# Second layer norm of a patch-embedding, circulant-attention and soft-expert tower folded into the products behind it

### What is the reference?

```python
def _layernorm(x, axis=-1, eps=1e-05):
    m = jnp.mean(x, axis=axis, keepdims=True)
    v = jnp.var(x, axis=axis, keepdims=True)
    return (x - m) / jnp.sqrt(v + eps)

# tokens: x (64, 224, 224, 3), patches of 16 -> 196 tokens of 768, W (768, 192), b
h = patches(x) @ W + b

# attention on _layernorm(h): 12 heads, a circulant mix per head
z_star = softmax(einsum('bnc,ch->bhn', x, W_A), axis=-1)
roll = z_star[:, :, (pos[None, :] - pos[:, None]) % N] / N
out = einsum('bhij,bhjd->bhid', roll, V(x @ W_V)) ... @ W_proj + b_proj
h = h + out

# experts on X = _layernorm(h): 8 experts of 4 slots, hidden 24
Xn = X * (1.0 / (sqrt(square(X).sum(-1)) + 1e-6))
sp = l2_normalize(slot_params, axis=1) * scale
logits = einsum('bmd,dnp->bmnp', Xn, sp)
D = softmax(logits, axis=1)                      # over tokens
C = softmax(logits.reshape(b, m, n * p), axis=2) # over slots
X_tilde = einsum('bmd,bmnp->bnpd', Xn, D)
H = gelu(einsum('bnpd,ndh->bnph', X_tilde, W_down) + b_down)
Y_tilde = einsum('bnph,nhd->bnpd', H, W_up) + b_up
h = h + einsum('bnpd,bmnp->bmd', Y_tilde, C)
```

### Which lines change?

- The unit-length, mean-free `xn` is no longer made. `turn_units` transposes `h1` itself; the slots are made mean-free once (`slot_means`, `center_slots`), so that their product with `h1` needs only the token's scale. The scale comes in at `logits_scaled` and `dispatch_scaled`; the mean comes out through one more column of `h1` in `slot_inputs` and the subtraction in `slots_normed`.
- Logits are made per image with tokens on the partitions and 32 slots as columns; they are turned for the softmax over tokens, where before they were made with slots on the partitions and turned for the softmax over slots.
- The square roots are ScalarE `Sqrt` activations on the variance, with a table load before them and another before `Exp`; GpSimd takes the subtraction and the normalization of the softmax over slots.
- The expert biases are two products of their own (`up_biases`). For images 1, 3, 5 and 7 TensorE brings `h1` into PSUM (`carry`) and ScalarE copies the output; VectorE adds the other four.
- Turned units and logits stand between the inverses and projections; 28 filler products stay of 97.

```diff
-ACT_UNITS = 5
 DVE_CROSS = (0, 4)
+ACT_OUT = (1, 3, 5, 7)
...
-        h1 = sb("h1", [HALF, IMAGES, 2, DIM])
+        h1 = sb("h1", [HALF, IMAGES, 2, DIM + 2])
...
-        Y = (V[0], V[1], I, J)
+        Y = (V[0], I, V[1], J, V[0], A[0], V[1], A[1])
...
+        def scale_of(g):
+            return scale2[:, span(FFN[g]), :].rearrange("p b c -> p c b").unsqueeze(3).to_broadcast(
+                [HALF, 2, len(FFN[g]), SLOTS])
+        def added_by(n):
+            return sum(m not in ACT_OUT for m in range(n + 1))
+        def spread(v, k):
+            return v.unsqueeze(2).to_broadcast([HALF, k, SLOTS])
...
-                sp.wait_ge(s_o, n + 1)
-                sp.dma_start(out_v[:, n, :, :], h1[:, n, :, :]).then_inc(s_stored, 16)
+                if n in ACT_OUT:
+                    sp.wait_ge(s_o_act, ACT_OUT.index(n) + 1)
+                else:
+                    sp.wait_ge(s_o, added_by(n))
+                sp.dma_start(out_v[:, n, :, :], h1[:, n, :, 0:DIM]).then_inc(s_stored, 16)
...
-            def roots(p):
...
+            def combine_sub(g):
+                pool.wait_ge(s_cmax, g + 1)
+                k = 2 * len(FFN[g])
+                nc.gpsimd.tensor_tensor(c_s[g][:, 0:k, :], lg[g][:, :, :, :].rearrange("p c b s -> p (c b) s"),
+                                        spread(c_m[g][:, 0, 0:k], k), ALU.subtract).then_inc(s_csub, 1)
+            def combine_norm(g):
+                pool.wait_ge(s_crec, g + 1)
+                k = 2 * len(FFN[g])
+                nc.gpsimd.tensor_tensor(c_n[g][:, 0:k, :], c_e[g][:, 0:k, :], spread(c_m[g][:, 2, 0:k], k),
+                                        ALU.mult).then_inc(s_cn, 1)
             def value_weights_low():
...
+            def bias_blocks():
+                pool.wait_ge(s_pack, 16)
+                for i in range(2):
+                    last = nc.gpsimd.tensor_scalar(one_blk[:, i, :, :],
+                                                   mask[:, i, :].unsqueeze(1).to_broadcast([128, QI, SLOTS]), one, None,
+                                                   ALU.mult)
+                last.then_inc(s_oneblk, 1)
...
+            nc.gpsimd.memset(ln_eps[:, :], LN_EPS)
+            nc.gpsimd.memset(mean_of[:, :], 1.0 / DIM)
...
+            bias_blocks()
...
-            roots(0)
             crossed(7)
-            roots(1)
-            roots(2)
-            roots(3)
-            roots(4)
-            roots(5)
+            combine_sub(0)
+            combine_sub(1)
+            combine_norm(0)
+            combine_norm(1)
...
-            def unit(n):
...
+            def roots(p):
+                if p == 0:
+                    act.wait_ge(s_fill, 3)
+                act.wait_ge(s_mv2, p + 1)
+                im = span(NORMS2[p])
+                var = h1[:, im, :, DIM + 1]
+                nc.scalar.activation(root[:, 0, im, :], var, ACT.Sqrt, scale=float(DIM))
+                nc.scalar.activation(root[:, 1, im, :], var, ACT.Sqrt, bias=ln_eps[0:HALF, :]).then_inc(s_root, 1)
             def spectra_high(n):
...
-            def turned_units(n):
...
+            def turned(n):
                 act.wait_ge(s_xt, n + 1)
-                if n >= QI:
-                    act.wait_ge(s_lp, 1)
-                nc.scalar.copy(xn_t[n % QI][:, :, :], halves_of(turn_bank(n), CH, TOK)).then_inc(s_xnt, 1)
-            def logits_out(g):
...
+                after(act, s_lp, n - QI + 1)
+                nc.scalar.copy(h1_t[n % QI][:, :, :], halves_of(turn_bank(n), CH, TOK)).then_inc(s_h1t, 1)
...
-                nc.scalar.activation(d_e[g][0:m, :], lg[g][0:m, :], ACT.Exp, bias=d_m[g][0:m, 0:1],
+                nc.scalar.activation(d_e[g][0:m, :], F[g][0][0:m, 0:TOK], ACT.Exp, bias=d_m[g][0:m, 0:1],
                                      accum_out=d_m[g][0:m, 1:2]).then_inc(s_dexp, 1)
-            def dispatch_out(g):
...
+            def output(n):
+                act.wait_ge(s_Y, n + 1)
+                nc.scalar.copy(h1[:, n, :, 0:DIM], halves_of(Y[n], HALF, DIM)).then_inc(s_o_act, 1)
...
+            load_table(ACT.Sqrt, 1)
             mixed_sine(2)
             mixed_sine(3)
+            turned(0)
             mixed_sine(4)
+            turned(1)
+            roots(0)
             mixed_sine(5)
+            turned(2)
             mixed_sine(6)
-            unit(0)
+            turned(3)
+            roots(1)
             mixed_sine(7)
-            unit(1)
-            unit(2)
-            turned_units(0)
-            turned_units(1)
-            unit(3)
-            unit(4)
-            turned_units(2)
-            turned_units(3)
-            logits_out(0)
-            turned_units(4)
-            turned_units(5)
+            turned(4)
+            roots(2)
+            turned(5)
+            roots(3)
+            turned(6)
+            roots(4)
+            turned(7)
+            roots(5)
+            load_table(ACT.Exp, 2)
             dispatch_exp(0)
-            turned_units(6)
-            turned_units(7)
             combine_exp(0)
-            dispatch_out(0)
-            logits_out(1)
+            slots_out(0)
             dispatch_exp(1)
-            slots_out(0)
-            dispatch_out(1)
             combine_exp(1)
-            load_table(ACT.Gelu, 1)
+            load_table(ACT.Gelu, 3)
             gelu(0)
...
             combine_out(1)
+            gelu(1)
             y_out(0)
-            gelu(1)
+            output(1)
+            output(3)
             y_out(1)
+            output(5)
+            output(7)
...
             def stats2(n):
...
                 for c in range(2):
-                    last = nc.vector.bn_stats(st2[:, n, c, :], h1[:, n, c, :])
+                    last = nc.vector.bn_stats(st2[:, n, c, :], h1[:, n, c, 0:DIM])
                 last.then_inc(s_st2, 1)
             def moments2(p):
...
                     for c in range(2):
-                        last = nc.vector.bn_aggr(mv2[:, n, c, :], st2[:, n, c, :])
+                        last = nc.vector.bn_aggr(h1[:, n, c, DIM:DIM + 2], st2[:, n, c, :])
                 last.then_inc(s_mv2, 1)
-                dve.wait_ge(s_mv2, p + 1)
-                im = span(NORMS2[p])
-                nc.vector.tensor_scalar(root_in[:, 0, im, :], mv2[:, im, :, 1], float(DIM), None, ALU.mult)
-                nc.vector.tensor_scalar(root_in[:, 1, im, :], mv2[:, im, :, 1], LN_EPS, None,
-                                        ALU.add).then_inc(s_root_in, 1)
             def unit_scale(p):
...
                 nc.vector.reciprocal(scale2[:, im, :], norm2[:, im, :]).then_inc(s_s2, 1)
-                if NORMS2[p][-1] < ACT_UNITS:
-                    dve.wait_ge(s_s2, p + 1)
-                    nc.vector.scalar_tensor_tensor(shift2[:, im, :], mv2[:, im, :, 0], -1.0, scale2[:, im, :], ALU.mult,
-                                                   ALU.mult).then_inc(s_shift2, 1)
-            def unit(n):
...
+            def logits_scaled(g):
+                dve.wait_ge(s_lp, FFN[g][-1] + 1)
+                dve.wait_ge(s_s2, norm_of(NORMS2, FFN[g][-1]) + 1)
+                k = 2 * len(FFN[g])
+                l_t = V[g][0:HALF, 0:k * SLOTS].rearrange("p (c b s) -> p c b s", c=2, s=SLOTS)
+                nc.vector.tensor_tensor(lg[g][:, :, :, :], l_t, scale_of(g), ALU.mult).then_inc(s_lg, 1)
             def slot_max(g):
-                dve.wait_ge(s_lg, g + 1)
+                dve.wait_ge(s_lt, g + 1)
                 m = 32 * len(FFN[g])
-                nc.vector.tensor_reduce(d_m[g][0:m, 0:1], lg[g][0:m, :], AX.X, ALU.max,
+                nc.vector.tensor_reduce(d_m[g][0:m, 0:1], F[g][0][0:m, 0:TOK], AX.X, ALU.max,
                                         negate=True).then_inc(s_dmax, 1)
+            def dispatch_scaled(g):
+                dve.wait_ge(s_dp, g + 1)
+                m = 32 * len(FFN[g])
+                d_p = F[g][0][0:HALF, 0:2 * m].rearrange("p (c b s) -> p c b s", c=2, s=SLOTS)
+                nc.vector.tensor_tensor(d_t[g][:, :, :].rearrange("p c (b s) -> p c b s", s=SLOTS), d_p, scale_of(g),
+                                        ALU.mult).then_inc(s_dt, 1)
             def slot_recip(g):
...
                 dve.wait_ge(s_xsp, g + 1)
-                nc.vector.tensor_scalar(xs[g][0:m, :], F[g][1][0:m, 0:DIM], d_m[g][0:m, 2:3], None,
-                                        ALU.mult).then_inc(s_xsn, 1)
-            def spread(v, k):
-                return v.unsqueeze(2).to_broadcast([HALF, k, SLOTS])
-            def combine_sub(g):
...
+                nc.vector.tensor_scalar(xs[g][0:m, :], F[g][1][0:m, 0:DIM], F[g][1][0:m, DIM:DIM + 1],
+                                        d_m[g][0:m, 2:3], ALU.subtract, ALU.mult).then_inc(s_xsn, 1)
+            def combine_max(g):
                 k = 2 * len(FFN[g])
-                dve.wait_ge(s_lt, g + 1)
-                l_t = F[g][1][0:HALF, 0:k * SLOTS].rearrange("p (k s) -> p k s", s=SLOTS)
-                nc.vector.tensor_reduce(c_m[g][:, 0, 0:k], l_t, AX.X, ALU.max).then_inc(s_cmax, 1)
```

(235 more changed lines are left out.)

24 lines of the change are left out of this document (2 added, 22 removed).

### What did one profiled run look like?

The page is one execution under the profiler, slowest core; times in us unless marked ns, Lnnn a source line. Parts: engine busy times, 40 slices in busy tenths (PEclk is TensorE's granted clock), DMA queues, the critical chain, the costliest instruction groups (busy, mean ns, idle before and its releaser), DMA issues.

```text
span 107.2 us, 2457 instructions; the slowest of 8 cores (102.3 to 107.2 us)
## 1 busy us (share of the span) xinstructions
PE 92.8 (87%) x937; PEld 87.0 (81%) x937; DVE 71.8 (67%) x221; ACT 48.2 (45%) x118; POOL 47.2 (44%) x54
## 2 busy tenths in 40 slices
PE   5803999999969579999999997999999999999850
PEld 5703999998969579999899887988999989888620
DVE  0005968897785694055636798899999996952880
ACT  5005844843861903804855512211119948495100
POOL 4000003498796383355340997488993740000000
PEclk9995579999999966999999999999999999999999
DMA  1798989996910000000000000000000000000185
GB/s 35 149 187 252 265 312 300 251 246 161 353 42 26 8 0 0 3 6 0 0 0 6 0 0 0 0 3 0 0 6 3 0 6 0 0 6 0 44 247 159
DMA packets 4893, 8.24 MB, mean 77 GB/s; under 512 B 463, under 2 KB 4016, under 8 KB 4882
## 3 DMA queue, kind: packets, MB, share of 16 engines
q1 hardware_dynamic: 4738, 7.99, 25.9%
q10 hardware_dynamic: 144, 0.10, 0.9%
HBM read 6.89 MB, written 1.20 MB: 75 GB/s over the span
## 4 chain that ended last, share of the span: by engine, by line
PE 46%; DMA 22%; issue 9%; POOL 8%; DVE 8%; ACT 3%; DVEq 0%; SPq 0%; POOLq 0%
PE bank L1025 42%; DMA x_raw<-in_x 22%; POOL u_spec L410 4%; PE bank L1173 3%; DVE x_lo L691 2%; ACT xln L482 2%; DVE h L862 2%; POOL sumdif L394 1%; POOL v_cross L405 1%; POOL sumdif L395 1%; DVE z_n L741 1%; PE bank L1192 1%; DVE h L699 1%; DVE st L706 1%; ACT x_hi L476 0%
## 5 line engine op out<-in xcount | busy, mean ns | idle before, releaser
L1025 PE MATMUL bank<-w_tok_hi,x_hi 128*98 128x192 f32 x96 | 25.6, 266 | 5.3 <-DVE x_lo L691 5.0
L1025 PE MATMUL bank<-w_tok_lo,x_hi 128*98 128x192 f32 x96 | 25.3, 263 | 0.0
L1025 PE MATMUL bank<-w_tok_hi,x_lo 128*98 128x192 f32 x96 | 25.2, 263 | 0.0
L1025 PEld LDWEIGHTS bank<-w_tok_hi,x_hi 128*98 128x98 f32 x96 | 16.9, 176 | 5.7 <-DVE w_tok_lo L868 5.3
L1025 PEld LDWEIGHTS bank<-w_tok_lo,x_hi 128*98 128x98 f32 x96 | 16.9, 176 | 0.0
L1025 PEld LDWEIGHTS bank<-w_tok_hi,x_lo 128*98 128x98 f32 x96 | 16.8, 175 | 0.0
L386 POOL TENSOR_TENSOR rstd<-var,neg_halves 98x2 f32<-98x2 f32 (+1 forms) x7 | 8.1, 1161 | 18.2 <-issue 16.0
L1025 PE MATMUL bank<-w_tok_hi 128*98 128x192 f32 x97 | 14.1, 269 | 0.0
L1025 PE MATMUL bank<-w_p,mix 96*98 96x192 f32 (+1 forms) x64 | 11.9, 328 | 0.1
L410 POOL TENSOR_TENSOR u_spec<-v_own,v_cross 98x384 f32<-98x384 f32 x8 | 8.7, 1090 | 7.3 <-DVE v_own L751 6.0
L1025 PEld LDWEIGHTS bank<-w_tok_hi 128*98 128x98 f32 x97 | 10.5, 164 | 0.6 <-issue 0.6
(11 more groups left out here) (112 smaller groups left out, 203.5 us busy)
## 6 DMA issues: line engine op xcount, KB each, us to landing
x_raw<-in_x SPq DMA_DIRECT2D x5, 588.0 KB, 11.9
x_raw<-in_x SPq DMA_DIRECT2D x9, 196.0 KB, 8.0
out<-h SPq DMA_DIRECT2D x8, 147.0 KB
w_tok<-in_w_tok SPq DMA_DIRECT2D x3, 192.0 KB, 8.2
pack<-in_pack SPq DMA_DIRECT2D x1, 514.0 KB, 10.7
pack<-in_pack SPq DMA_DIRECT2D x1, 375.2 KB
pack<-in_pack SPq DMA_DIRECT2D x1, 162.0 KB, 9.6
w_vz<-in_w_vz SPq DMA_DIRECT2D x1, 153.0 KB, 9.7
```

The source lines that it names most:

```text
L1025: return nc.tensor.matmul(dst, lhsT, rhs, start=start, stop=stop)
```

### How long did it take before?

| | |
|---|---|
| time, median of 3 (lowest to highest) | 107.35 us (106.43 to 107.78) |
| the profiled execution: time from first to last instruction of its slowest core, 7 (all cores) | 107.2 us (102.3 to 107.2) |
| PE, PEld busy | 87%, 81% |
| DVE, ACT, POOL busy | 67%, 45%, 44% |
| DVE busy in 70-75, 75-80, 80-85, 85-90 us | 4.93, 4.77, 4.69, 4.72 us of 5 |
| PE busy in 70-75, then 75-95, then 95-100 us | 4.63 of 5, 20.00 of 20, 4.72 of 5 |
| logits, 32 matmul instructions (`bank<-xn_t,slots_n`) | 1.8 us |
| fillers, 97 matmul instructions (`bank<-w_tok_hi`) | 14.1 us |
| roots on POOL, 6 | 8.1 us, 1353 ns each |
| one slot maximum, one combine maximum on DVE | 358 ns, 416 ns |
| unit pass of ACT (half an image), of DVE | 540 ns, 372 ns |

### What did the forecast say?

The end is set by TensorE's program order with the chain softmax, slot inputs, experts, outputs. TensorE's added and removed work cancel, late parts lose 1.5 us and win 1.4: 107.5 us, between 104.3 and 110.3.

### Did it help?

The kernel now needs 12.2% more time.

The changed kernel takes 120.56 us (119.39 to 127.53) against 107.35 us (106.43 to 107.78): ratio 1.1217, 95% interval 1.1141 to 1.1292. It is 12% slower and outside the forecast range. A time is the median of all executions, while a ratio leaves out those in which the cores of one die ran slower than the rest, where enough others remain, so the two need not agree.

What follows compares the result with a forecast made beforehand.

Steps and rivals of the forecast that it cites:

- Fillers and new work cancel on TensorE: TensorE: 69 removed fillers (6.2 us) against logits (3 to 4 us) and carries, biases (4 us); nothing gained or lost.
- Image loop: Between project 3 and the end of project 7: 3 us added, 2.1 given back; project 7 ends 1 us later.
- First exponential: Behind the last image's square roots and a 1.3 us table load; begins near 89.5 us instead of 88.95.
- Order of slot norm and second exponential: Slot maximum 1 precedes slots normed 0 (0.8 us), and dispatch exponential 1 waits for slots out 0.
- Output tail: Outputs at the end: four on two engines take 1 us where five took 2.43, less the carries just before.
- The strongest way to the other side: Faster: logits and carries fit wholly where fillers stood, every tail link shortened, 104.3 us; chance 0.28.

### Why was the prediction wrong?

The prediction was 107.5 us, between 104.3 and 110.3, with the likeliest outcome within 2%. The kernel took 120.56 us against 107.35, ratio 1.1217 (1.1141 to 1.1292).

**Main cause.** The new program makes TensorE wait 2.8 us for the first dispatch exponential, ahead of the first turn (transposition) of dispatch weights, and again 1.5 and 0.9 us behind it. With 69 of its 97 filler products gone nothing fills these waits, and its granted clock went from 1.00 to 0.50 (2.4 to 1.2 GHz) for most of the expert stage. From the second turn of the head scores, which the cores reach 60 to 65 us in, to the end the kernel is 12.8 us longer. With 43 fillers put into these three gaps alone the clock stayed at 1.00 there, and 4.5 us of it were gone (116.23 us, ratio 1.0789). It is the largest single part, not all. The others, each undone by itself on top of the fillers: the roots on ScalarE 2.5 us; the outputs split over two engines, with their carries, 2.5 us; the order of slot norm and second exponential 1.0 us. These add up to 10.5 of 12.8 us. The last two were not undone together, and the last 2.3 us were not isolated; if the parts add up, they lie behind the first turn of dispatch weights, since ahead of it nothing is left (24.89 us against 24.99 before).

**Fillers and new work cancel on TensorE: the step that failed.** The prediction weighed 6.2 us of removed fillers against added work and found "nothing gained or lost". That is a sum of busy time. The new work went largely into the image loop, while the waits of the expert stage were made longer and lost their fillers; what that did to the clock cost 4.5 us and stood in the sum at nothing. Nowhere did the forecast ask what the clock would do; it was read at 1.00 before and taken as given. The profile before could have warned: it had hardly any wait of TensorE from 65 us to the end of the stage, so any new gap was a new state. How fragile the level is the runs show: with only the 2.8 us gap filled the clock fell behind the 1.5 and 0.9 us waits (117.55 us). Taking fillers out alone does far less. The kernel before without its 62 late fillers had only waits of up to 0.83 us and took 108.71 us, ratio 1.0123 (1.0000 to 1.0245). Even there the clock fell on three of eight cores of the profiled execution; these took 2.0 to 2.9 us longer from the second turn of dispatch weights to the last output, while the other five were 0.8 us faster than before. So the clock's part of the 12% needs both, the longer waits and the missing fillers. The Trainium skill, on the page "TensorE: Matmul & The Clock Gate", section "HAM oscillation — how this bites in real kernels", describes a kernel whose waits for DMA between groups of matmuls send the clock back to half rate. This trace agrees, though its waits are for ScalarE and VectorE: eight logits instructions take 0.80 us ahead of the gap and 1.43 us behind it.

**Image loop: right in kind, too small.** The projection of the last image was to end 1 us later. The turn behind it started 22.30 us behind the second turn of the head scores, against 19.46: 2.8 us later. The logits took 0.63 us for eight instructions, 0.08 each, and had been put at 0.04 to 0.07. From the second turn of the head scores on, the loop gained 40 logits instructions and four turns of 0.34 us and lost 19 fillers of about 0.1 us, which gives 2.7 us; at 0.04 to 0.07 us for a logits instruction the same count gives 1.1 to 2.3, so 1 us was low even by the forecast's own price. Yet this delay cost nothing by itself. With roots and outputs undone and the logits still in the loop, the first turn of dispatch weights came 24.89 us behind the second turn of the head scores, against 24.99 before: what was done early had not to be done later.

**First exponential: the step was named, and its size missed.** It was to start 0.5 us later than before; it started 3.6 us later, measured from the same turn (27.56 against 23.96 us). The chain ran through the last turned copy, two roots, a 1.28 us table load and 0.2 us of its first activation; giving the roots back to GpSimd took 1.8 us out at this place and 0.7 us ahead of it, together 2.5. The saved GpSimd `pow` (1353 ns each) had stood beside other work, the table load stood in front of what everybody waits for. ScalarE had been idle for 1.75 us just ahead of the last turned copy, so roots and load might have gone there; that was not tried. The forecast had the load but assumed saved VectorE work would pay for it. The Trainium skill, page "ScalarE: Activation LUTs", section "Table sets: the hidden batching unit", advises to batch activations by set because exp and sqrt lie in different sets; this trace agrees, with two loads of 1.28 us each for going to the roots and back. The same page, section "What ACT_TABLE_LOAD costs", gives about 2.66 us for a switch; here the first dispatch exponential began 1.41 us after the load did, and the measurement decides.

**Order of slot norm and second exponential: right, and larger.** VectorE took the maxima of the second group ahead of norming the slot inputs of the first, and ScalarE copied the turned slot inputs ahead of the second exponential. This was put at 0.8 us. Undone alone (with the roots on GpSimd), the time between the two turns of dispatch weights fell from 5.91 to 4.32 us, 1.6 us, of which the stretch to the last output took 0.6 back.

**Output tail: wrong sign.** Two engines were to save about 1.4 us, less the carries. They cost 2.5: with carries and split undone, 0.7 us ahead of the first turn of dispatch weights, 0.9 between the second and the last output, and 0.9 between the last output and the end. The copy of `y` for the second group stood behind two outputs on ScalarE, and TensorE waited 1.19 us for it. The last four outputs then end within 0.5 us of each other (113.67 to 114.14), and the stores behind them end 4.2 us later, against 3.0 us where one engine released them one by one, 0.5 us apart. That their bunching is the reason is not shown: with the gaps filled and the same bunching the eight cores took from 3.9 to 5.6 us.

**The strongest way to the other side** (logits and carries wholly where fillers stood, every link of the tail shortened, 104.3 us) did not come: the new work did not lie where the fillers had, and the tail grew longer.

### What carries over to other kernels?

Fillers are not a cost to be summed against work: for each one taken out, ask what wait it covered, and whether the granted clock lives through that wait bare. Compare such kernels by marks that every core shows; with them a loss of 12.8 us could be split although whole times scatter by 1 us. Work moved to an idle engine must be looked at for what it stands in front of there: a table load ahead of the exponential, or two output copies ahead of the one copy that four outputs need.

### What did the runs show of the hardware?

TensorE's granted clock fell from 1.00 to 0.50 behind a wait of 2.8 us on all eight cores, and, with that gap filled, behind one of 1.50 and one of 0.87 us close together, again on all eight. Behind shorter waits it fell on some cores only: behind one of 0.85 us on five cores while three kept 1.00, and behind waits of 0.83 and 0.58 us on three while five kept 1.00. The same wait thus does not always cost the same. With the 0.85 us wait, identical programs on eight cores part by up to 0.9 us between the two turns of dispatch weights (5.90 to 6.85 us); with the gaps filled and the clock at 1.00 they stay within 0.02 us.
